# Setup of a fused two-layer kernel: the gate and up matrices loaded in halves, their magnitudes summed by ScalarE and VectorE together

## Chip, cores and metric

The kernel runs on 1 core of a Trainium2 chip. The metric is the device time of one execution in microseconds (us). Three runs of the kernel before took 925.95 us in the median (924.07 to 929.5).

## What is computed

The reference is two layers of a gated block on x (32 x 64 tokens of 512 channels, float32), each with an attention and a feed-forward part (FFN). The part that matters here is the weights of the first FFN, which are rounded to -1, 0 or 1 by the mean magnitude of the whole matrix:

```python
def bitlinear(x, w, scale):
    w_mean = jnp.mean(jnp.abs(w))
    w_q = jnp.clip(jnp.round(w / (w_mean + EPS)), -1.0, 1.0)
    w_eff = w_q * w_mean * scale
    return jnp.einsum('...i,oi->...o', x, w_eff)

x = x + tanh(g_xattn[0]) * L0_xattn(layernorm(x), ctx_4096, ...)
x = x + tanh(g_ffn[0]) * L0_ffn(layernorm(x), w_gate, w_up, w_down, ...)
x = x + tanh(g_xattn[1]) * L1_xattn(layernorm(x), ctx_4096, ...)
x = x + tanh(g_ffn[1]) * L1_ffn(layernorm(x), codebooks, ...)
```

w_gate and w_up have 1376 rows of 512, w_down 512 rows of 1376. No element of a matrix can be rounded before the magnitudes of all its elements are summed.

## The kernel before, in words

`flamingo` runs blocks one after the other: a setup (`prepare`), the first attention, the first FFN, the second attention, the second FFN. The engines meet at the end of each block, so the first attention starts when the last engine is through with the setup. The change touches the setup alone.

**Loads.** All large loads of the setup are issued by SyncE (SP), in order, into one queue: x in four DMAs, the gate matrix, two tiles of the context, the up matrix, the down matrix in four DMAs. `FirstFfnRaw.load` (L72 to L80) loads gate and up as [128 partitions, 11 chunks, 512]: one DMA for the 10 full chunks (L75) and one, the tail, for the last 96 rows (L76). Both count on one semaphore, 16 each.

**The chain of one matrix.** (1) ScalarE (ACT) sums the magnitudes: `abs_sums` (L184 to L193), for gate and up over the 10 full chunks in one instruction of 5120 columns and over the tail in one of 512, for down in four of 1376. Each is an ACTIVATE with an accumulated output and a short read-out of the accumulator. It waits for the matrix' whole semaphore (32). (2) TensorE (PE) adds over the partitions with a matmul against ones: `total` (L231 to L233), which waits for ScalarE's sums. (3) VectorE (DVE) makes the mean and its reciprocal from it, in four small steps, and then rounds the matrix in parts of 2560, 2560 and 512 columns, two instructions each: `make_ternary` (L283 to L298). (4) PE transposes the rounded matrix in groups of up to four 128 x 128 blocks: `turn` (L235 to L243). (5) ScalarE copies each group out of PSUM with a Sign: `copies` (L195 to L200). In the down matrix VectorE takes every second group (L335).

**Order on each engine, written out by hand.** ACT: the square root of the norm, sums of gate, tanh of the gates, the block-diagonal queries QD of the first attention (L209), copies of groups 0 to 3, sums of up, the masked keys KM (L216, which needs the key product that PE makes at L260), copies 4 to 7, sums 0 and 1 of down, copies 8 to 10, sums 2 and 3 of down, the values (L223), all copies of up and down. PE: the query product (L255), total of gate, turns 0 to 3, the key product (L260), turns 4 to 7, total of up, turns 8 to 10, the value product (L265), total of down, the other turns. DVE: statistics of x, the norm's constants, the copies and products up to L321, then `make_ternary` of gate, of up, two small products, `make_ternary` of down, its copies. GpSimd (POOL) clears buffers and builds masks; it clears the tile of the sums first of all.

Of the kernel before, what the change touches and what calls it, by code (L numbers as in the profile page):

```python
# [8 lines left out]
ALU = mybir.AluOpType  # L9
ACT = mybir.ActivationFunctionType  # L10
AX = mybir.AxisListType

P = 128
B, S, D = 32, 64, 512
N = B * S // P
BPT = P // S
KD = D // P
# [4 lines left out]
FF = 1376  # L22
FJ = (FF + P - 1) // P
FR = FF - (FJ - 1) * P
# [39 lines left out]
class FirstFfnRaw:  # L64


    def __init__(self, nc, c):
        sb = lambda n, s, dt=F32: c.enter_context(nc.sbuf_tensor("w0_" + n, s, dt))
        self.gate, self.up, self.down = sb("raw_gate", [P, FJ, D]), sb("raw_up", [P, FJ, D]), sb("raw_down", [P, KD, FF])
        self.loaded = [[c.enter_context(nc.semaphore(f"w0_raw_loaded{w}_{k}")) for k in range(1 if w < 2 else KD)] for w in range(3)]  # L70

    def load(self, sp, io, w):  # L72
        if w < 2:
            dst, src = (self.gate, self.up)[w], io[("L0_ffn_w_gate", "L0_ffn_w_up")[w]]
            sp.dma_start(dst[:, 0:FJ - 1, :], src[0:(FJ - 1) * P, :].rearrange("(j p) k -> p j k", p=P)).then_inc(self.loaded[w][0], 16)  # L75
            sp.dma_start(dst[0:FR, FJ - 1, :], src[(FJ - 1) * P:FF, :]).then_inc(self.loaded[w][0], 16)  # L76
        else:
            src = io["L0_ffn_w_down"].rearrange("(o p) f -> o p f", p=P)
            for o in range(KD):
                sp.dma_start(self.down[:, o, :], src[o]).then_inc(self.loaded[2][o], 16)  # L80
# [5 lines left out]
def prepare(nc, io, sh, rw, a0):  # L86


    with ExitStack() as c:  # L89
        sb = lambda n, s, dt=F32: c.enter_context(nc.sbuf_tensor("w0_" + n, s, dt))  # L90
        sem = lambda n: c.enter_context(nc.semaphore("w0_" + n))
        raw = [r[:, :, :].rearrange("p a b -> p (a b)") for r in (rw.gate, rw.up, rw.down)]
# [12 lines left out]
            sem(n) for n in ("small_loaded", "small_turned", "spread", "xn_ready", "constants"))  # L105
        x_loaded = [sem(f"x_loaded{k}") for k in range(N // XT)]
        stat_ready, aggregated, std_ready, step = sem("stat_ready"), sem("aggregated"), sem("std_ready"), sem("vector_step")
        abs_summed, totals, scaled, ternary = sem("abs_summed"), sem("totals"), sem("scaled"), sem("ternary")
        transposed, copied_act, copied_dve, gates = sem("transposed"), sem("copied_act"), sem("copied_dve"), sem("gates")
        block = c.enter_context(nc.Block())  # L110

        whole = [(P, 0, (FJ - 1) * D), (FR, (FJ - 1) * D, D)]
        summed = [whole, whole, [(P, o * FF, FF) for o in range(KD)]]
        HALF = (FJ - 1) // 2
        by_rows = [(P, 0, HALF * D), (P, HALF * D, HALF * D), (FR, (FJ - 1) * D, D)]
        parts = [by_rows, by_rows, summed[2]]
        first_part = [0, 3, 6, 10]

        groups = []
        for w, dst in enumerate((sh.gateT, sh.upT)):  # L120
            for j in range(FJ):
                n = P if j < FJ - 1 else FR
# [53 lines left out]
        @block.scalar  # L176
        def _(act):
            a0.load(act, io)
            act.wait_ge(aggregated, N)
            act.activation(std[:, :], mv[:, :, 1], ACT.Sqrt, bias=sh.eps[:, :]).then_inc(std_ready, 1)  # L180
            act.wait_ge(constants, 7)
            n = 0

            def abs_sums(w, ks=None):  # L184
                nonlocal n
                for k, (rows, at, cols) in enumerate(summed[w]):
                    if ks is None or k in ks:
                        act.wait_ge(rw.loaded[w][k if w == 2 else 0], 16 if w == 2 else 32)
                        if n:
                            act.wait_ge(abs_summed, n)  # L190
                        act.activation(trash[:, :] if w == 2 else tern[w][0:rows, at:at + cols], raw[w][0:rows, at:at + cols], ACT.Abs,
                                       accum_out=sums[0:rows, w, k:k + 1]).then_inc(abs_summed, 1)
                        n += 1  # L193

            def copies(gs):  # L195
                for g in gs:
                    if not on_vector(g):
                        _, w, at, rows, cols, dst = groups[g]
                        act.wait_ge(transposed, g + 1)
                        act.activation(dst, pT[g % 4][0:cols, 0:len(at), 0:rows], ACT.Sign).then_inc(copied_act, 1)  # L200

            abs_sums(0)
            act.wait_ge(spread, 1)
            act.activation(sh.tanh_g[:, :], gates_in[:, :], ACT.Tanh).then_inc(gates, 1)
            act.wait_ge(a0.padded, 5)
            act.wait_ge(a0.q_done, 1)
            for h in range(Q4):
                rows = slice(TB * h, TB * h + TB)
                i = act.activation(a0.QD[rows, 0, :, h, :], pA[rows, :].rearrange("p (t c) -> p t c", t=NT),  # L209
                                   ACT.Identity, bias=a0.bias[rows, 0:1])  # L210
            i.then_inc(a0.QD_ready, 1)
            copies(range(0, 4))
            abs_sums(1)
            act.wait_ge(a0.k_done, 1)
            for r in range(R4):
                i = act.activation(a0.KM[:, 0, r, LEFT:LEFT + D], pA[:, :], ACT.Identity, bias=a0.kb[:, r:r + 1], scale=a0.rmask[:, r:r + 1])  # L216
            i.then_inc(a0.KM_ready, 1)
            copies(range(4, 8))
            abs_sums(2, (0, 1))
            copies(range(8, FJ))  # L220
            abs_sums(2, (2, 3))
            act.wait_ge(a0.v_done, 1)
            act.activation(a0.v[:, LEFT:LEFT + D], pA[:, :], ACT.Identity, bias=a0.bias[:, 2:3]).then_inc(a0.v_copied, 1)  # L223
            copies(range(FJ, 2 * FJ))
            copies(range(2 * FJ, len(groups)))

        @block.tensor
        def _(pe):
            pe.wait_ge(constants, 7)

            def total(w):  # L231
                pe.wait_ge(abs_summed, sum(len(p) for p in summed[:w + 1]))
                pe.matmul(pS[w][:, 12:16], sh.ones[:, :], sums[:, w, :], start=True, stop=True).then_inc(totals, 1)  # L233

            def turn(gs):  # L235
                for g in gs:
                    part, w, at, rows, cols, dst = groups[g]
                    pe.wait_ge(ternary, part + 1)
                    if g >= 4:
                        pe.wait_ge(copied_dve if on_vector(g - 4) else copied_act, before(g - 4))  # L240
                    for k in range(len(at)):
                        mm = pe.transpose(pT[g % 4][0:cols, k, 0:rows], tern[w][0:rows, at[k]:at[k] + cols], sh.identb[0:rows, 0:rows])
                    mm.then_inc(transposed, 1)  # L243

            pe.wait_ge(small_loaded, 16 * 5)
            pe.wait_ge(a0.loaded, a0.loads)
            pe.matmul(pB[:, 0:7], sh.ones[:, :], gates_row[:, :], start=True, stop=False, skip_group_check=True)
            pe.matmul(pB[:, 7:11], a0.bias_row[:, :], sh.ident[0:4, 0:4], start=False, stop=True, skip_group_check=True).then_inc(small_turned, 1)
            pe.wait_ge(a0.w_sorted, 1)
            for w in range(4):  # L250
                mm = pe.transpose(pA[:, w * P:(w + 1) * P], a0.wsort[:, :] if w == 3 else a0.wnat[:, w, :], sh.ident[:, :])
            mm.then_inc(a0.w_turned, 1)
            pe.wait_ge(a0.w_ready, 1)
            pe.wait_ge(xn_ready, 1)
            pe.matmul(pA[:, :], a0.wT[:, 0, :], a0.xn[:, 0, :], start=True, stop=True).then_inc(a0.q_done, 1)  # L255
            total(0)
            turn(range(0, 4))
            pe.wait_ge(a0.QD_ready, 1)
            pe.wait_ge(a0.ctx_loaded[0], 32)
            pe.matmul(pA[:, :], a0.wT[:, 1, :], a0.ctx[:, 0, :], start=True, stop=True).then_inc(a0.k_done, 1)  # L260
            turn(range(4, 8))
            total(1)
            turn(range(8, FJ))
            pe.wait_ge(a0.KM_ready, 1)
            pe.matmul(pA[:, :], a0.wT[:, 2, :], a0.ctx[:, 0, :], start=True, stop=True).then_inc(a0.v_done, 1)  # L265
            total(2)
            turn(range(FJ, len(groups)))

        @block.vector
        def _(dve):  # L270
            st = Steps(dve, step, 0, 0)

            def stats(n):
# [6 lines left out]
                dve.wait_ge(stat_ready, n * XT + XT)  # L280
                dve.bn_aggr(mv[:, n * XT + XT - 1, :], sh.stats[:, n * XT + XT - 1, :]).then_inc(aggregated, 1)

            def make_ternary(w):  # L283
                dve.wait_ge(totals, w + 1)
                mean = sh.wmean[:, w:w + 1]
# [6 lines left out]
                for k, (rows, at, cols) in enumerate(parts[w]):  # L292
                    here = slice(at, at + cols)
                    n = first_part[w] + k
# [24 lines left out]
            dve.tensor_copy(a0.wT[:, :, :].rearrange("p w n -> p (w n)"), pA[:, :]).then_inc(a0.w_ready, 1)  # L319
            dve.wait_ge(spread, 1)  # L320
            dve.tensor_scalar(a0.kb[:, :], a0.rmask[:, :], a0.bias[:, 1:2], None, ALU.mult)  # L321
            make_ternary(0)
            make_ternary(1)
            dve.wait_ge(gates, 1)
            dve.tensor_tensor(a0.gbo[:, :], a0.bias[:, 3:4], sh.tanh_g[:, 0:1], ALU.mult)
# [1515 lines left out]
```

## Time and profile before

| what | value |
|---|---|
| median of 3 runs | 925.95 us |
| the profiled execution's own time | 926.92 us |
| its span | 925.2 us |
| mean granted TensorE clock | 0.942 of full |
| PE busy | 795.1 us (86%) |
| DVE busy | 721.9 us (78%) |
| ACT busy | 586.7 us (63%) |
| the block of the setup | the first 68.5 us of the span |

Times in the trace's rows are us from the start of the span. The busy shares are those of the whole span; the setup is short beside it and has a pattern of its own. In the rows, "idle before <-releaser" is what the engine waited for just ahead of the instruction. A duration given with "x4" covers four instructions merged into one row. SPq, ACTq and POOLq are the issues of DMAs on those engines' queues, and their length is the time the engine took to issue them, not the time of the transfer.

### The profile page before, as it was taken

Reading aid. Unit: us, or ns where it says so; the run is one execution under the profiler, and the core shown is the slowest. Engines: PE = TensorE matmul, PEld = TensorE weight load, DVE = VectorE, ACT = ScalarE, POOL = GpSimd, SP = SyncE. Lnnn points to the kernel's source line nnn. Section 1 sums busy time; section 2 is a strip of 40 time slices with the busy share of each in tenths; the row PEclk is TensorE's granted clock in tenths of the full one; section 3 lists DMA queues with packets and bytes.
Section 4 is the critical chain, followed back from the end, with each engine's and each line's share of the span. In section 5 each row is a group of like instructions: output and inputs, shape, how many; then the busy total and the mean of one; then the engine's idle time right before and its main releaser. Section 6 shows DMA issues by size and latency. Waiting matters only on the chain. (4 is left out here: it accounts for less than half of the span.)

```text
span 925.2 us, 17665 instructions
## 1 busy us (share of the span) xinstructions
PE 795.1 (86%) x6401; PEld 586.2 (63%) x6416; DVE 721.9 (78%) x1403; ACT 586.7 (63%) x1135; POOL 108.7 (12%) x121
## 2 busy tenths in 40 slices
PE   0368999999999996299999758999999999958997
PEld 0246777776777775156556446777777777637876
DVE  6466688888888878779999768988888788845678
ACT  0875687877878775478888625575665756633430
POOL 5004422332242231000000010000000000000000
PEclk9969999999999997599999978999999999977999
DMA  8700000000000000140000051000000000000004
GB/s 305 269 1 23 13 13 24 12 11 23 11 11 11 12 2 1 63 78 1 0 0 0 1 103 56 12 12 24 11 12 22 11 23 1 1 1 1 0 1 182
DMA packets 20143, 31.45 MB, mean 34 GB/s; under 512 B 5184, under 2 KB 6336, under 8 KB 20096
## 3 DMA queue, kind: packets, MB, share of 16 engines
q1 hardware_dynamic: 19600, 30.76, 11.2%
q8 instruction: 28, 0.46, 0.2%
q14 instruction: 19, 0.16, 0.1%
q10 hardware_dynamic: 336, 0.07, 0.0%
q0 software_dynamic: 160, 0.00, 0.0%
HBM read 26.63 MB, written 4.19 MB: 33 GB/s over the span
## 5 line engine op out<-in xcount | busy, mean ns | idle before, releaser
L492 PE MATMUL a_pM<-a_KM,a_QD 128*128 128x192 f32 x512 | 115.1, 348 | 1.6 <-PEq L89 1.1
L665 DVE TENSOR_REDUCE a_nmax<-a_pM 128x8 fp32r<-128x384 f32 x128 | 69.3, 542 | 59.1 <-PE a_pM L494 58.9
L479 POOL TENSOR_TENSOR a_VM<-a_vT,ones 32x544 f32<-32x544 f32 x64 | 87.2, 1362 | 190.2 <-PE a_pY L517 125.1
L517 PEld LDWEIGHTS a_pY<-a_ET,a_VM 128*64 128x64 f32 x2176 | 74.2, 141 | 47.7 <-issue 46.8
L492 PEld LDWEIGHTS a_pM<-a_KM,a_QD 128*128 128x128 f32 x512 | 83.1, 191 | 15.6 <-issue 9.5
L568 ACT ACTIVATE a_E<-a_pM 128x384 f32<-128x384 f32 x128 | 62.9, 492 | 43.8 <-PE a_pM L501 43.0
L517 PE MATMUL a_pY<-a_ET,a_VM 128*64 128x48 f32 (+2 forms) x2176 | 87.1, 228 | 0.6 <-ACT a_yraw L593 0.6
L673 DVE STREAM_TRANSPOSE a_ET<-a_E 128x1024 f32<-128x1024 f32 x64 | 78.1, 1221 | 0.0
L1186 PE MATMUL a_pX<-a_xT,a_wq 128*128 128x128 f32 x512 | 67.7, 287 | 0.0
L1186 PEld LDWEIGHTS a_pX<-a_xT,a_wq 128*128 128x128 f32 x512 | 62.0, 198 | 4.2 <-DVE a_xT L1370 0.9
L1430 DVE TENSOR_REDUCE a_nmax<-a_pM 128x8 f32<-128x512 f32 x64 | 41.2, 686 | 29.0 <-PE a_pM L1190 29.0
L501 PE MATMUL a_pM<-a_nmax,a_identR 128*128 128x384 f32 x128 | 58.8, 459 | 2.4 <-DVE a_nmax L665 2.4
L683 DVE RECIPROCAL a_rec<-a_den 128x128 f32<-128x128 f32 x64 | 58.7, 923 | 0.3 <-ACT a_den L582 0.3
L1385 DVE RECIPROCAL a_rec<-a_den 128x512 f32<-128x512 f32 x16 | 53.4, 3338 | 1.7 <-ACT a_den L1299 1.7
L605 ACT ACTIVATE a_QD<-a_pP,a_bias 32x512 f32<-32x512 f32 x60 | 40.7, 678 | 22.1 <-PE a_pP L537 21.3
L792 PE MATMUL f_pG<-f0w,f_xqT 128*128 128x344 bf16 x256 | 49.2, 316 | 4.7 <-DVE f_inter L877 3.4
L1291 ACT ACTIVATE a_E<-a_pE 128x512 f32<-128x512 f32 x64 | 34.7, 595 | 25.3 <-PE a_pE L1167 25.3
L1299 ACT ACTIVATE a_den<-a_pY 32x256 f32<-32x256 f32 x128 | 48.1, 376 | 1.5
L792 PE MATMUL f_pU<-f0w,f_xqT 128*128 128x344 bf16 x256 | 48.8, 314 | 0.0
L1298 ACT ACTIVATE a_yraw<-a_pY 32x256 f32<-32x256 f32 x128 | 47.7, 373 | 1.5
L877 DVE TENSOR_TENSOR f_inter<-f_pU,f_r 128x344 f32<-128x344 f32 x64 | 32.7, 510 | 15.6 <-ACT f_r L833 15.3
L615 ACT ACTIVATE a_KM<-a_pP,a_kb,a_rmask 128x512 f32<-128x512 f32 x60 | 43.5, 781 | 0.4
(321 smaller groups left out, 1740.0 us busy)
## 6 DMA issues: line engine op xcount, KB each, us to landing
a_ctx<-in_ctx SPq DMA_DIRECT2D x32, 256.0 KB
x<-in_x SPq DMA_DIRECT2D x4, 1024.0 KB, 9.6
out<-x SPq DMA_DIRECT2D x16, 256.0 KB, 2.0
w_raw_down<-in_L_ffn_w_down SPq DMA_DIRECT2D x4, 688.0 KB, 14.1
w_raw_gate<-in_L_ffn_w_gate SPq DMA_DIRECT2D x1, 2560.0 KB, 18.8
w_raw_up<-in_L_ffn_w_up SPq DMA_DIRECT2D x1, 2560.0 KB, 17.6
f0w<-in_L_ffn_codes SPq DMA_DIRECT2D x4, 512.0 KB, 9.1
a_wq_in<-in_L_xattn_Wq SPq DMA_DIRECT2D x1, 1024.0 KB, 5.6
```

The source lines that it names most:

```text
L479: pool.tensor_tensor(VM[rows, a, :, :, 0, n, :], vT[rows, :, :, :], ones, ALU.mult).then_inc(spread, 1)
L492: pe.matmul(p[:, i, :, :], QD[:, a, t, :, :].rearrange("p n t -> p (n t)"), KM[:, a, :, TB * t:TB * t + W0], start=(i == 0), stop=False, s ...
L501: pe.matmul(pM[m % NBM][:, :, :, :].rearrange("p i r c -> p (i r) c"), identR[:, :], row, start=False, stop=True, skip_group_check=True).t ...
L517: mm = pe.matmul(pY[a][r // 2][rows, lo:hi], VM[:, a, j, r, :, :, :].rearrange("p e n d -> p (e n d)"), ET[:, r, at:at + hi - lo], start=( ...
L568: act.activation(dst, pM[m % NBM][:, :, :, :], ACT.Exp, scale=HD0 ** -0.5).then_inc(exped, 1)
L665: dve.tensor_reduce(nmax[:, m, :], pM[m % NBM][:, :, :, :].rearrange("p i r c -> p (i r) c"), AX.X, ALU.max, negate=True).then_inc(maxed, 1)
L673: dve.transpose(ET[:, :, part], E[:, :, part]).then_inc(flipped, 1)
L683: dve.reciprocal(rec[:, part], den[:, part]).then_inc(inverted, 1)
L792: mm = pe.matmul(p[:, :], xqT[:, b, k, :], w[:, k, ch * FC:(ch + 1) * FC], start=(k == 0), stop=(k == KD - 1))
L1186: mm = pe.matmul(pX[:, g, :], wq[:, k, g, :], xT[:, k, :], start=(k == 0), stop=(k == KD - 1))
L1299: i = act.activation(den[mine, b, :, :], pY[at + 32:at + 64, b, kp // 2, :, :], ACT.Copy)
L1385: dve.reciprocal(rec[:, :, :, :], den[:, :, :, :]).then_inc(inverted, 1)
```

## The change

Gate and up are each loaded with three DMAs in place of two: chunks 0 to 4, chunks 5 to 9, the tail of 96 rows. The first half has a semaphore of its own; the second half and the tail share the other. ScalarE sums the magnitudes of the first half (2560 columns) and of the tail (512), VectorE those of the second half, with one TENSOR_REDUCE that takes absolute values. VectorE's sum of gate stands ahead of `make_ternary(0)`, that of up between `make_ternary(0)` and `make_ternary(1)`. PE's total of gate and up waits for both engines. The down matrix is loaded and summed as before. The number of sums that the total adds (a tile of [128, 4] per matrix, cleared at the start) has room for the third.

```diff
-            sp.dma_start(dst[:, 0:FJ - 1, :], src[0:(FJ - 1) * P, :].rearrange("(j p) k -> p j k", p=P)).then_inc(self.loaded[w][0], 16)
-            sp.dma_start(dst[0:FR, FJ - 1, :], src[(FJ - 1) * P:FF, :]).then_inc(self.loaded[w][0], 16)
+            half = (FJ - 1) // 2
+            for n in range(2):
+                rows = slice(n * half, n * half + half)
+                sp.dma_start(dst[:, rows, :], src[n * half * P:(n + 1) * half * P, :].rearrange("(j p) k -> p j k", p=P)).then_inc(self.loaded[w][n], 16)
+            sp.dma_start(dst[0:FR, FJ - 1, :], src[(FJ - 1) * P:FF, :]).then_inc(self.loaded[w][1], 16)
...
-            def abs_sums(w, ks=None):
+            def abs_sums(w, ks):
                 nonlocal n
-                for k, (rows, at, cols) in enumerate(summed[w]):
-                    if ks is None or k in ks:
-                        act.wait_ge(rw.loaded[w][k if w == 2 else 0], 16 if w == 2 else 32)
+                for k, (rows, at, cols) in enumerate(parts[w]):
+                    if k in ks:
+                        act.wait_ge(rw.loaded[w][k if w == 2 else min(k, 1)], 32 if w < 2 and k else 16)
...
-            abs_sums(0)
+            abs_sums(0, (0, 2))
...
-            abs_sums(1)
+            abs_sums(1, (0, 2))
...
             def total(w):
-                pe.wait_ge(abs_summed, sum(len(p) for p in summed[:w + 1]))
+                pe.wait_ge(abs_summed, (2, 4, 8)[w])
+                if w < 2:
+                    pe.wait_ge(vector_summed, w + 1)
...
+            def second_half_sum(w):
+                rows, at, cols = parts[w][1]
+                dve.wait_ge(rw.loaded[w][1], 32)
+                dve.tensor_reduce(sums[0:rows, w, 1:2], raw[w][0:rows, at:at + cols], AX.X, ALU.add,
+                                  apply_absolute_value=True).then_inc(vector_summed, 1)
...
+            dve.wait_ge(constants, 1)
+            second_half_sum(0)
             make_ternary(0)
+            second_half_sum(1)
             make_ternary(1)
```

## Rows read from the trace of the kernel before

The columns of the windows are: the window, its us, busy us (and instructions) of PE, PEld, DVE, ACT and POOL, granted TensorE clock, mean busy share of the DMA engines, GB/s.

**Rows 1.** Busy time by window, from the gate's landing to its total

```profile
25.30:31.40 6.10, 1.73 (x4) 0.50 (x2) 0.03 (x1) 5.98 (x5) 0.00 (x0) 1.00 1.04 388
```

**Rows 2.** Timeline of the gate stage: start us, us, engine, instruction, idle before

```profile
25.31 4.47 ACT L191 ACTIVATE w_tern<-w_raw_gate 128x5120 bf16<-128x5120 f32 x1 [5.40 <-DMA w_raw_gate<-in_L_ffn_w_gate]
...
29.97 0.63 ACT L191 ACTIVATE w_tern<-w_raw_gate 96x512 bf16<-96x512 f32 x1
...
30.74 0.59 PE L233 MATMUL pS<-w_sums,ones 128*128 128x4 f32 x2 [4.30 <-ACT w_tern L191]
31.37 0.16 DVE L286 TENSOR_REDUCE w_tot<-pS 128x1 f32<-128x4 f32 x1 [6.92 <-PE pS L233]
...
32.14 1.55 DVE L295 TENSOR_SCALAR w_raw_gate<-w_raw_gate,w_inv 128x2560 f32<-128x2560 f32 x1
...
35.92 2.06 ACT L200 ACTIVATE f0w<-pT 128x512 bf16<-128x512 bf16 x4 [1.07 <-PE pT L242]
```

**Rows 3.** Timeline of the up stage

```profile
36.96 2.02 PE L260 MATMUL pA<-a_ctx,a_wT 128*128 128x512 f32 x2
...
38.01 4.47 ACT L191 ACTIVATE w_tern<-w_raw_up 128x5120 bf16<-128x5120 f32 x1
...
38.77 1.53 PE L242 MATMUL pT<-identb,w_tern 128*128 128x128 bf16 x16
...
43.29 2.75 ACT L216 ACTIVATE a_KM<-pA,a_kb,a_rmask 128x512 f32<-128x512 f32 x4
...
44.07 0.16 DVE L286 TENSOR_REDUCE w_tot<-pS 128x1 f32<-128x4 f32 x1 [5.01 <-PE pS L233]
```

**Rows 4.** Timeline: the down stage's total, and the first issue of the next block

```profile
55.73 0.16 DVE L286 TENSOR_REDUCE w_tot<-pS 128x1 f32<-128x4 f32 x1 [3.71 <-PE pS L233]
...
68.51 0.36 SPq L461 DMA_DIRECT2D a_ctx<-in_ctx  x1
```

**Rows 5.** Groups of VectorE by line and form: busy us, mean ns

```profile
L883 DVE TENSOR_REDUCE f_amax<-f_inter 128x1 f32<-128x344 f32 x64 | 31.9, 499 | 0.0
...
L972 DVE TENSOR_REDUCE q_asum<-q_centred 128x1 f32<-128x512 f32 x5 | 3.4, 680 | 0.0
```

**Rows 6.** SyncE's queue in the timeline: start of an issue, its length

```profile
4.97 2.48 SPq L75 DMA_DIRECT2D w_raw_gate<-in_L_ffn_w_gate  x1
7.49 6.76 SPq L76 DMA_DIRECT2D w_raw_gate<-in_L_ffn_w_gate  x1
...
16.31 7.00 SPq L76 DMA_DIRECT2D w_raw_up<-in_L_ffn_w_up  x1
23.35 3.84 SPq L80 DMA_DIRECT2D w_raw_down<-in_L_ffn_w_down  x4
```

**Rows 7.** DMA issues: KB each, us from issue to landing

```profile
w_raw_gate<-in_L_ffn_w_gate SPq DMA_DIRECT2D x1, 2560.0 KB, 18.8
...
w_raw_gate<-in_L_ffn_w_gate SPq DMA_DIRECT2D x1, 192.0 KB, 17.7
w_raw_up<-in_L_ffn_w_up SPq DMA_DIRECT2D x1, 192.0 KB, 18.5
```

**Rows 8.** The down matrix' tile: its four loads, from issue to landing

```profile
DMA to landing us min/median/max: 12.9/14.1/15.7
```

**Rows 9.** Windows while x and the gate are loaded

```profile
14.00:16.00 2.00, 0.13 (x1) 0.04 (x1) 2.00 (x8) 0.00 (x0) 1.39 (x8) 1.00 1.05 390
...
22.00:24.00 2.00, 0.21 (x1) 0.00 (x0) 1.86 (x7) 0.00 (x0) 0.00 (x0) 1.00 1.07 266
```

**Rows 10.** Windows at the start of the first attention

```profile
68.40:72.20 3.80, 3.49 (x8) 2.32 (x9) 0.56 (x1) 0.00 (x0) 3.68 (x3) 0.50 0.23 69
72.20:90.00 17.80, 14.04 (x77) 10.23 (x75) 13.79 (x17) 11.09 (x20) 8.10 (x5) 0.95 0.04 16
```

**Rows 11.** Timeline of PE there: the same four matmuls, early and later

```profile
72.15 1.49 PE L492 MATMUL a_pM<-a_KM,a_QD 128*128 128x192 f32 x4
...
78.57 0.81 PE L492 MATMUL a_pM<-a_KM,a_QD 128*128 128x192 f32 x4
```

More of the change, by code:

```diff
@@ L69, in __init__ @@
         self.gate, self.up, self.down = sb("raw_gate", [P, FJ, D]), sb("raw_up", [P, FJ, D]), sb("raw_down", [P, KD, FF])
-        self.loaded = [[c.enter_context(nc.semaphore(f"w0_raw_loaded{w}_{k}")) for k in range(1 if w < 2 else KD)] for w in range(3)]
+        self.loaded = [[c.enter_context(nc.semaphore(f"w0_raw_loaded{w}_{k}")) for k in range(2 if w < 2 else KD)] for w in range(3)]
     def load(self, sp, io, w):
@@ L107, in prepare @@
         stat_ready, aggregated, std_ready, step = sem("stat_ready"), sem("aggregated"), sem("std_ready"), sem("vector_step")
-        abs_summed, totals, scaled, ternary = sem("abs_summed"), sem("totals"), sem("scaled"), sem("ternary")
+        abs_summed, vector_summed, totals, scaled, ternary = sem("abs_summed"), sem("vector_summed"), sem("totals"), sem("scaled"), sem("ternary")
         transposed, copied_act, copied_dve, gates = sem("transposed"), sem("copied_act"), sem("copied_dve"), sem("gates")
         block = c.enter_context(nc.Block())
-        whole = [(P, 0, (FJ - 1) * D), (FR, (FJ - 1) * D, D)]
-        summed = [whole, whole, [(P, o * FF, FF) for o in range(KD)]]
         HALF = (FJ - 1) // 2
         by_rows = [(P, 0, HALF * D), (P, HALF * D, HALF * D), (FR, (FJ - 1) * D, D)]
-        parts = [by_rows, by_rows, summed[2]]
+        parts = [by_rows, by_rows, [(P, o * FF, FF) for o in range(KD)]]
         first_part = [0, 3, 6, 10]
```

## The prediction

> **What bounds the setup now.** I read the timeline of the first 68.5 us, because the setup is one block and the next begins only behind its last instruction [rows 4]. The busy shares of the page say nothing of it. Then I followed who waits for whom. In the gate stage one engine works: between 25.3 and 31.4 us ACT is busy 5.98 of 6.10 us, DVE 0.03 [rows 1]. The chain is: the gate's last bytes land at 7.49 + 17.7 = 25.2 us [rows 6, 7]; ACT, idle until then, starts at 25.31 and sums 5120 and then 512 columns; PE starts its total at 30.74, having waited for ACT; DVE reads it at 31.37 after 6.92 us of idleness [rows 2]. So the sum takes 30.74 - 25.31 = 5.43 us from landing to total, all of it on the path.
>
> From there the path goes DVE (rounding), PE (transposes), ACT, whose copies of groups 0 to 3 start at 35.92, having waited for PE [rows 2], and end at 37.98. From 38.01 on ACT itself is the path: the sums of up last until KM starts at 43.29, 5.28 us, and DVE sits idle for 5.01 us until 44.07 [rows 3]. Behind KM, ACT's list goes straight on (copies, sums of down) to down's total, which DVE reads at 55.73 after waiting 3.71 us for it [rows 4]. Behind that come rounding and transposes, then the end: the next block's first issue is at 68.51 [rows 4]. A microsecond taken out of ACT's sums of gate or of up should thus take one off the start of the first attention, and nothing later in the kernel refers to absolute time.
>
> **The change, part by part.**
>
> *DVE's sum of 2560 columns.* The trace has no such length. The same operation (absolute sum, float32, one result per partition) takes 680 ns for 512 columns, and a maximum 499 ns for 344 [rows 5]; the slope is 181 / 168 = 1.08 ns a column, so 2560 cost 0.68 + 2048 x 0.00108 = 2.89 us. Bounds: below, 1.55 us, which DVE needs for a multiplication over 2560 columns of this very tile [rows 2]; above, five sums of 512, 3.40 us. I take 2.87, near the first, since the row of 512 is the same operation; both ends stay for the range.
>
> *ACT's sum of half the columns.* 5120 columns take 4.47 us, 512 take 0.63 [rows 2]: 0.833 ns a column. 2560 fewer save 2.13 us, and the half takes 2.34.
>
> *Gate stage.* The first half lands at the latest with the old big load, 4.97 + 18.8 = 23.8 us [rows 6, 7]; by the stream's rate, 1.31 MB at 390 GB/s [rows 9] earlier, at 20.4. Even by the late figure ACT is through with half and tail (tail from 26.3 at worst, 0.63 for it, and of the two read-outs with their hand-overs, 0.33 in all, a part) by 27.2. DVE, free since 31.37 - 6.92 = 24.45 [rows 2], starts at the landing, 25.3, and ends at 28.17. PE's total starts at 28.2 in place of 30.74. **Gain 2.54 us**; Late next, in this stage, is DVE's sum.
>
> *Up stage.* ACT's copies of groups 0 to 3 end at 35.44. Its sums of up then take 5.28 - 2.13 = 3.15 us and end at 38.6. The data are there: the last of up lands at 16.31 + 18.5 = 34.8 [rows 6, 7]. KM needs the key product, which ended at 38.98 [rows 3] and moves with the gate stage to 36.4, so KM starts at 38.6 in place of 43.29: **2.13 us more**, 4.67 us in all. DVE finishes gate's rounding at 39.06 - 2.54 = 36.5 (it was idle 5.01 before 44.07), sums up until 39.4, and PE's total follows at once; PE's transposes of groups 4 to 7 stand ahead of it and ended at 40.3, now 37.8 [rows 3]. So DVE begins up's steps at 40.05 in place of 44.07, and gets to down's 4.0 us earlier, at 52.02 - 4.0 = 48.0. DVE reads down's total at 55.73 - 4.67 = 51.1, so the DVE time added lies in its old idleness: of 3.71 us of wait about 3.0 remain. That is the cover; without it 2.87 us would stand on the path.
>
> *Down stage.* KM (2.75 us) and the copies of groups 4 to 7 (2.06, as groups 0 to 3 [rows 2, 3]) stand ahead of down's first sum, so ACT wants it at 38.6 + 4.8 = 43.4. Down's DMAs are issued by 27.2 [rows 6] and land at most 15.7 us later [rows 8], 42.9 for the last. No new wait.
>
> *Issues.* SP issues two DMAs more, one for gate and one for up. The two old L76 issues stood 6.76 and 7.00 us [rows 6], with the queue full of data; an issue of 0.6 us more ahead of them fits in. At 14.3, when SP was free again, the gate was still 10.9 us from landing, so the stream does not run dry. Cost nothing; bounds under the first rival. The added waits on PE and DVE are on semaphores that the chain above already contains; behind PE's wait at the gate stand only the gate's own turns, and ACT's QD needs nothing of them.
>
> *Sum.* 2.54 + 2.13 = 4.67 us, say 4.7. The profiled execution took 926.92 us (span 925.2), 1.0 more than the median; it would become 922.2 (span 920.5), and the median of 925.95 would become **921.3**. With the sum at its bounds (3.40 and 1.55 us) the gain is 4.1 to 6.0.
>
> **Rivals.**
>
> *1. The extra DMA delays the landing.* If each boundary between DMAs stalls the stream, the gate's last byte comes later and both sums with it. For: around the boundary of gate's big load and tail the rate falls to 266 GB/s from 390 [rows 9], a loss of 0.64 us in that window, and tail and big load land 1.4 us apart for 192 KB. Against: inside x's four DMAs, with boundaries of the same full-partition kind, the rate in the window of 14 to 16 us is 390. Taking 0.6 to 1.4 us, the time would be 921.9 to 922.7; up's stage isn't touched, its data have time. The Trainium skill, page "DMA: Bandwidth & Descriptors", section "Anatomy of one DMA", gives about 2.0 us as the fixed part of each DMA (fitted on another issue path); were it serial here, an estimate from that page alone would be a gain 2.0 us smaller, 923.3. By that rule four x loads would leave gaps in the stream, and the row at 14 to 16 us shows none. Chance 0.13.
>
> *2. The transfer of down becomes the bound.* ACT wants it at 43.4, its last landing was bounded at 42.9 above; if the added issues push SP's stands and the down loads 2 to 3 us later, ACT waits in the down stage and the gain is about 2.2: 923.7. Against: the queue always holds a backlog. Chance 0.05.
>
> *3. Slower: TensorE's clock.* Before the block's end PE waits a lot, and at the start of the first attention the granted clock is 0.50, that is 1.2 GHz, and 0.95 in the 18 us behind [rows 10]. The same four matmuls take 1.49 us early and 0.81 later [rows 11], so in a stretch bound by PE every us at the low level loses 0.46. If the shifted pattern keeps the clock low longer after the barrier, 10.2 us of it take the whole gain and from 20.4 us on the kernel is over 0.5% slower; 22 us would give 921.3 + 10.1 = 931.4. For: low-level stretches come and go in the setup. Against: PE's own work is unchanged and its gaps get shorter. Chance 0.05.
>
> *4. More gain.* DVE's sum runs at the pace of the multiplication (6.0 us of gain, 920.0), or the clock comes back earlier: at the start of the attention up to 3.8 us at the low level [rows 10] hold 1.7 us. Together about 919. Chance 0.07.
>
> **How the numbers follow.** My forecast, both cuts paying, has 0.70, with 919.9 to 922.7 as its own range. About 0.5% (4.6 us) is what a measurement can tell from no change, and the forecast of 4.7 stands on that line: slightly over half of its 0.70 goes to faster (0.37), 0.33 to the same. Rival 1 and 2 (0.18) are the same, rival 4 (0.07) faster, rival 3 (0.05) slower. Faster 0.44, same 0.51, slower 0.05. The range is 918.5 to 924.3: it holds the forecast, rivals 1, 2 and 4 and the repeat of runs that lay 5 us apart for one kernel, and leaves rival 3 and the outer ends of the others.
>
> **What would show it.** The gate's last landing at 25.2; a DVE sum of 2.9 us starting there; PE's total near 28.2; DVE, not ACT, as its releaser; KM at about 38.6; DVE's reading of down's total at about 51.1; the first issue of the next block near 63.8 (68.51 before). I am wrong in the cost if DVE's sum is over 3.4 us, wrong in the load if the landing is past 25.9, wrong in the chain if the block's end moves by much less than KM's start, and wrong about what follows if the end of the span moves by something else than the end of the setup.

## The result, and the profile after

The changed kernel took 921.38 us in the median of 15 runs (918.78 to 924.84), the kernel before, run beside it, 926.04 us (923.63 to 929.73). The ratio is 0.9954 with a 95% interval of 0.9942 to 0.9966: 3.1 to 5.4 us less. The profiled execution has a span of 920.8 us against 925.2, with a granted clock of 0.941 against 0.942.

The setup tells it more sharply than the total. This is its timeline after the change (start, us, engine, instruction, idle before), at the places of [rows 2], [rows 3] and [rows 4]:

```profile
19.62 2.34 ACT L192 ACTIVATE w_tern<-w_raw_gate 128x2560 bf16<-128x2560 f32 x1
...
24.54 0.63 ACT L192 ACTIVATE w_tern<-w_raw_gate 96x512 bf16<-96x512 f32 x1 [2.50 <-DMA w_raw_gate<-in_L_ffn_w_gate]
24.62 2.82 DVE L289 TENSOR_REDUCE w_sums<-w_raw_gate 128x1 f32<-128x2560 f32 x1 [0.56 <-DMA w_raw_gate<-in_L_ffn_w_gate]
...
27.59 0.56 PE L236 MATMUL pS<-w_sums,ones 128*128 128x4 f32 x2 [1.54 <-DVE w_sums L289]
28.19 0.16 DVE L295 TENSOR_REDUCE w_tot<-pS 128x1 f32<-128x4 f32 x1 [0.74 <-PE pS L236]
...
32.74 2.07 ACT L201 ACTIVATE f0w<-pT 128x512 bf16<-128x512 bf16 x4 [3.31 <-PE pT L245]
...
34.83 2.34 ACT L192 ACTIVATE w_tern<-w_raw_up 128x2560 bf16<-128x2560 f32 x1
...
35.80 2.81 DVE L289 TENSOR_REDUCE w_sums<-w_raw_up 128x1 f32<-128x2560 f32 x1
...
37.98 2.76 ACT L217 ACTIVATE a_KM<-pA,a_kb,a_rmask 128x512 f32<-128x512 f32 x4
...
38.76 0.35 PE L236 MATMUL pS<-w_sums,ones 128*128 128x4 f32 x2 [1.28 <-DVE w_sums L289]
39.15 0.16 DVE L295 TENSOR_REDUCE w_tot<-pS 128x1 f32<-128x4 f32 x1 [0.54 <-PE pS L236]
...
42.54 1.37 ACT L192 ACTIVATE w_trash<-w_raw_down 128x1376 bf16<-128x1376 f32 x1
...
50.43 0.16 DVE L295 TENSOR_REDUCE w_tot<-pS 128x1 f32<-128x4 f32 x1 [3.33 <-PE pS L236]
...
63.21 0.36 SPq L473 DMA_DIRECT2D a_ctx<-in_ctx  x1
```

Read it from the gate's landing, since that comes at 24.54 here and at 25.31 before, and a stage can't be compared by its absolute time. PE's total of gate now starts 3.05 us after ACT's first sum behind the landing (2.97 after DVE's, which starts 0.08 later), where it took 5.43 [rows 2], and its releaser is DVE, not ACT. To DVE's reading of that total it is 28.19 - 24.54 = 3.65 us, and 31.37 - 25.31 = 6.06 before: 2.41 us less. From DVE's reading of the total to ACT's first copies it is 4.55 us in both. In the up stage ACT comes from its first sum to KM in 3.15 us, where it took 5.28 [rows 3]: 2.13 us less. From DVE's reading of down's total (50.43) to the next block's first issue it is 12.78 us, and 12.78 before [rows 4]. DVE still waits 3.33 us ahead of down's total (3.71 before): the 2.81 us of its new sum lie in what was idle. From ACT's first instruction at the landing to the next block it is 38.67 us, 43.20 before: **4.53 us of gain in the chain**.

SyncE's queue, at the place of [rows 6]:

```profile
4.74 5.57 SPq L78 DMA_DIRECT2D w_raw_gate<-in_L_ffn_w_gate  x2
10.36 3.33 SPq L79 DMA_DIRECT2D w_raw_gate<-in_L_ffn_w_gate  x1
...
17.61 5.81 SPq L79 DMA_DIRECT2D w_raw_up<-in_L_ffn_w_up  x1
23.46 0.70 SPq L83 DMA_DIRECT2D w_raw_down<-in_L_ffn_w_down  x1
```

The stand of SP on the gate's tail was 6.76 us and is 3.33; the issues of the two halves take 5.57 us together, where that of the one large load took 2.48. SP turns to the down matrix at 23.46 as against 23.35: the two issues more cost the queue nothing.

The windows of [rows 9], after the change:

```profile
18.00:20.00 2.00, 0.00 (x0) 0.00 (x0) 1.86 (x13) 0.69 (x2) 0.00 (x0) 1.00 1.05 389
...
22.00:24.00 2.00, 0.02 (x1) 0.02 (x1) 1.93 (x6) 0.05 (x1) 0.00 (x0) 1.00 1.05 296
```

ACT starts on the first half at 19.62, right behind its square root (19.22 and 0.31 us long), so the half had landed by then and the boundary between the halves lies at or before that time. The rate stays at 389 GB/s from 18 to 20 us, and is 383 from 16 to 18. The dip at the tail is there as before, 296 GB/s in place of 266.

Behind the setup the two executions run 857.6 us (after, 920.8 - 63.21) and 856.7 us (before). The 4.4 us between the two spans are thus 0.77 of an earlier landing and 4.53 of the chain, less 0.9 given back behind it. Nothing shows the earlier landing to be the change's doing: with gate in halves it came at 25.19 and 25.24 in experiments 4 and 7. It can be seen already in x, which stands ahead of gate in the queue. DVE's second wait for a part of x ends at 11.35 before and at 10.95 after:

```profile
11.35 1.29 DVE L276 BATCH_NORM_STATS2 stats<-x 128x6 f32<-128x512 f32 x2 [0.57 <-DMA x<-in_x]
```

```profile
10.95 1.29 DVE L279 BATCH_NORM_STATS2 stats<-x 128x6 f32<-128x512 f32 x2 [0.41 <-DMA x<-in_x]
```

At the start of the first attention the clock of this execution is what it was [rows 10]:

```profile
63.10:66.90 3.80, 3.50 (x8) 2.31 (x9) 0.56 (x1) 0.00 (x0) 3.69 (x3) 0.50 0.22 69
66.90:84.70 17.80, 14.03 (x78) 10.24 (x77) 13.79 (x17) 11.38 (x20) 8.11 (x5) 0.97 0.05 16
```

### The profile page after: what moved, and what is told of

It is laid out like the page before. It is cut to its first block and busy times, and to the rows that moved or that the text cites. A ratio compares the mean times of both kernels' runs of the same rounds, so it can differ in the third digit from the quotient of the medians.

```text
span 920.8 us, 17672 instructions
## 1 busy us (share of the span) xinstructions
PE 797.0 (87%) x6401; PEld 587.7 (64%) x6416; DVE 726.4 (79%) x1405; ACT 583.0 (63%) x1135; POOL 108.9 (12%) x121
```

## Experiments

**What was to be told apart.** My theory: dividing the sums between two engines pays, 2.5 us in the gate stage and 2.1 in the up stage, and the time follows one to one because the setup is one chain. Rivals: the load in halves pays (ACT sums the first half while the second is on its way); the added DMA costs something at the landing; DVE's new work is itself on the path in the up stage. All edits are made to the changed kernel. "The chain" is the time from the first sum released by the gate's last landing to the next block's first issue, in one profiled execution each. Times are medians, with their ratio to the kernel before, run beside them: 925.86 us in the median for experiments 1, 2, 4 and 5, 925.45 for the others.

**1. Whole loads, divided sums.**

```diff
-            half = (FJ - 1) // 2
-            for n in range(2):
-                rows = slice(n * half, n * half + half)
-                sp.dma_start(dst[:, rows, :], src[n * half * P:(n + 1) * half * P, :].rearrange("(j p) k -> p j k", p=P)).then_inc(self.loaded[w][n], 16)
+            sp.dma_start(dst[:, 0:FJ - 1, :], src[0:(FJ - 1) * P, :].rearrange("(j p) k -> p j k", p=P)).then_inc(self.loaded[w][1], 16)
...
-                        act.wait_ge(rw.loaded[w][k if w == 2 else min(k, 1)], 32 if w < 2 and k else 16)
+                        act.wait_ge(rw.loaded[w][k if w == 2 else 1], 32 if w < 2 else 16)
```

> The sums are divided as in the change, but gate and up are loaded whole again (one DMA for the ten chunks, one for the tail), so that both engines start at the last landing. If dividing the sums is what pays: ACT's 2.34 + 0.63 us and two read-outs, 3.4 us, now end 0.55 us behind DVE's 2.82 us sum; the total of gate comes 0.5 to 0.6 us later than in the changed kernel, nothing changes in the up stage, the next block's first issue comes about 0.6 us later than 63.2 and the time is about 921.9 us. If the early landing of the first half is what pays: ACT's 2.34 us count in full, 923.9 us. If the extra DMA costs something at the landing (0.6 us or more), that comes back here and the time is 921.3 or less.

Measured: 921.62 us, ratio 0.9951 (0.9932 to 0.997). The timeline of this kernel:

```profile
24.59 2.34 ACT L189 ACTIVATE w_tern<-w_raw_gate 128x2560 bf16<-128x2560 f32 x1 [4.88 <-DMA w_raw_gate<-in_L_ffn_w_gate]
24.60 2.82 DVE L286 TENSOR_REDUCE w_sums<-w_raw_gate 128x1 f32<-128x2560 f32 x1 [0.37 <-DMA w_raw_gate<-in_L_ffn_w_gate]
...
27.88 0.59 PE L233 MATMUL pS<-w_sums,ones 128*128 128x4 f32 x2 [1.65 <-ACT w_tern L189]
28.51 0.16 DVE L292 TENSOR_REDUCE w_tot<-pS 128x1 f32<-128x4 f32 x1 [1.09 <-PE pS L233]
...
50.76 0.16 DVE L292 TENSOR_REDUCE w_tot<-pS 128x1 f32<-128x4 f32 x1 [3.33 <-PE pS L233]
...
63.12 0.36 SPq L470 DMA_DIRECT2D a_ctx<-in_ctx  x1
```

DVE reads the total of gate 28.51 - 24.59 = 3.92 us behind the landing, against 3.65 with halves, and ACT is the releaser of PE's total again. So beside divided sums the load in halves is worth 0.27 us, which no timing here could tell (921.62 against 921.38). The expectation said 0.5 to 0.6. It took ACT's way to PE's total as 3.4 us, and 3.29 were measured; and it took DVE's as the bare sum of 2.82, where with halves the start 0.08 us behind ACT's and 0.15 us from the sum's end to PE come on top. The next block doesn't come later for it: from down's total to its first issue it is 12.36 us here and 12.78 in the changed kernel. The granted clock of that stretch differs, first in this kernel, then in the changed one:

```profile
50.70:63.10 12.40, 8.61 (x89) 6.94 (x86) 10.19 (x21) 8.81 (x18) 0.00 (x0) 0.78 0.01 1
```

```profile
50.40:63.20 12.80, 9.22 (x88) 8.00 (x86) 10.19 (x21) 8.92 (x18) 0.00 (x0) 0.63 0.01 1
```

With 0.78 against 0.63 granted, PE is busy 0.6 us less with the same transposes. In the other eight profiled executions this stretch takes 12.70 to 12.78 us with 0.63 to 0.68 granted. That the clock shortened it here fits these rows; no experiment set the clock.

**2. Loads in halves, all sums on ACT.**

```diff
-            abs_sums(0, (0, 2))
+            abs_sums(0, (0, 1, 2))
...
-            abs_sums(1, (0, 2))
+            abs_sums(1, (0, 1, 2))
...
-            second_half_sum(0)
...
-            second_half_sum(1)
```

PE's totals wait for ACT's sums alone.

> Loads in halves as in the change, but ACT sums all three parts of both matrices and DVE none. If dividing the sums pays: in the gate stage ACT has the second half and the tail left at the landing, 3.4 us in place of 5.4, a gain of 2.0; in the up stage its sums take 5.3 + 0.3 us for one more instruction, so 2.4 us of the change's gain there are lost. The next block's first issue comes at about 66.2 to 66.8 us and the time is about 924.3. If loading in halves is what pays, the time stays near 921.4.

Measured: 923.94 us, ratio 0.9978 (0.9963 to 0.9994). Its landing, the reading of gate's total, and the next block:

```profile
24.65 2.34 ACT L192 ACTIVATE w_tern<-w_raw_gate 128x2560 bf16<-128x2560 f32 x1 [2.36 <-DMA w_raw_gate<-in_L_ffn_w_gate]
...
28.65 0.16 DVE L293 TENSOR_REDUCE w_tot<-pS 128x1 f32<-128x4 f32 x1 [4.42 <-PE pS L234]
...
66.17 0.36 SPq L469 DMA_DIRECT2D a_ctx<-in_ctx  x1
```

The chain takes 41.52 us, 1.68 less than before and 2.85 more than in the changed kernel. In the gate stage the load in halves pays although ACT does every sum, since the first half's sum no longer stands behind the landing. The four kernels together, us from the gate's landing to DVE's reading of its total:

| | ten chunks in one DMA | two halves |
|---|---|---|
| ACT sums everything | 6.06 | 4.00 |
| ACT and DVE divide the sum | 3.92 | 3.65 |

Each of the two cuts alone takes 2.1 us out of the gate stage, and both together 2.41. They are two ways of taking the same half sum of ACT from behind the landing, so they overlap. My theory was wrong to put the 2.5 us of this stage down to the division alone: with the load in halves, DVE's sum of gate adds 0.35. In the up stage ACT and DVE start their sums without waiting for data, loaded whole (experiment 1) or in halves, and there only the division pays.

**3. Gate divided, up not**: loads in halves, sums of up on ACT in three parts, `second_half_sum(1)` gone.

```diff
-            abs_sums(1, (0, 2))
+            abs_sums(1, (0, 1, 2))
...
-            second_half_sum(1)
```

> DVE shares the sum of gate alone; up is loaded in halves, but ACT sums its three parts, and DVE's sum of up is gone. If the two stages' gains add up: the gate stage as in the changed kernel (total of gate 3.0 us behind the landing), the up stage 5.5 us from ACT's first sum to KM in place of 3.15, so from the gate's landing to the next block's first issue 38.6 + 2.4 = 41.0 us (43.2 before, 38.6 changed), and 923.8 us. If the gate's share alone carried the gain, 38.6 and 921.4.

Measured: 923.07 us, ratio 0.997 (0.9954 to 0.9986). The chain takes 65.78 - 24.61 = 41.17 us. Its up stage and the next block:

```profile
34.90 2.34 ACT L192 ACTIVATE w_tern<-w_raw_up 128x2560 bf16<-128x2560 f32 x1
...
37.41 2.34 ACT L192 ACTIVATE w_tern<-w_raw_up 128x2560 bf16<-128x2560 f32 x1
...
39.94 0.63 ACT L192 ACTIVATE w_tern<-w_raw_up 96x512 bf16<-96x512 f32 x1
...
40.56 2.76 ACT L217 ACTIVATE a_KM<-pA,a_kb,a_rmask 128x512 f32<-128x512 f32 x4
...
65.78 0.36 SPq L472 DMA_DIRECT2D a_ctx<-in_ctx  x1
```

From the first sum to KM it is 5.66 us, against 3.15. The changed kernel's chain is 2.50 us shorter than this one's; 0.38 of that is the cost of a third instruction (5.66 - 5.28), and 2.12 what dividing up's sum gains over the kernel before. The stages add.

**4. The gate's sum on DVE twice.**

```diff
                 dve.wait_ge(rw.loaded[w][1], 32)
+                if w == 0:
+                    st.done(dve.tensor_reduce(tot[0:rows, 2:3], raw[w][0:rows, at:at + cols], AX.X, ALU.add,
+                                              apply_absolute_value=True))
```

> DVE sums the second half of gate twice, once into a scratch element. If DVE's gate sum is the path there, the next block's first issue moves by one sum and its wait, 2.9 us, to about 66.1 and the time to 924.3. If ACT or the landing sets the total, it moves by under 1 us. If the high cost of a sum were hidden, 0.

Measured: 923.74 us, ratio 0.9972 (0.9957 to 0.9987). Landing, second sum and next block:

```profile
25.19 0.63 ACT L192 ACTIVATE w_tern<-w_raw_gate 96x512 bf16<-96x512 f32 x1 [2.81 <-DMA w_raw_gate<-in_L_ffn_w_gate]
...
28.12 2.82 DVE L292 TENSOR_REDUCE w_sums<-w_raw_gate 128x1 f32<-128x2560 f32 x1
...
66.70 0.36 SPq L476 DMA_DIRECT2D a_ctx<-in_ctx  x1
```

The chain is 41.51 us, 2.84 more than in the changed kernel, for a sum of 2.82. In the changed kernel's gate stage DVE's sum is thus the path, one to one.

**5. Up's sum on DVE twice**: the same edit for the other matrix.

```diff
+                if w == 1:
+                    st.done(dve.tensor_reduce(tot[0:rows, 2:3], raw[w][0:rows, at:at + cols], AX.X, ALU.add,
+                                              apply_absolute_value=True))
```

> DVE sums the second half of up twice. If the added DVE work of the up stage lies in DVE's old idleness (3.33 us of wait left ahead of down's total), a further 2.9 us fit in: the next block's first issue stays at 63.2 within 0.1 us, the wait ahead of down's total shrinks to about 0.5 us, 921.4 us. If that sum is on the path: 924.3.

Measured: 920.87 us, ratio 0.9953 (0.9936 to 0.997). The two sums, the total of up, and the wait ahead of down's total:

```profile
35.95 2.81 DVE L290 TENSOR_REDUCE w_tot<-w_raw_up 128x1 f32<-128x2560 f32 x1
...
38.79 2.82 DVE L292 TENSOR_REDUCE w_sums<-w_raw_up 128x1 f32<-128x2560 f32 x1
...
42.36 0.16 DVE L298 TENSOR_REDUCE w_tot<-pS 128x1 f32<-128x4 f32 x1 [0.74 <-PE pS L236]
...
50.58 0.16 DVE L298 TENSOR_REDUCE w_tot<-pS 128x1 f32<-128x4 f32 x1 [0.26 <-PE pS L236]
```

The wait shrinks from 3.33 to 0.26 us, and down's total is read 25.88 us after the landing, 25.89 in the changed kernel. The added sum costs nothing, and nearly all the cover is then used.

**6. A smaller share for DVE in the gate.** Gate loaded in 5, 2 and 3 chunks and the tail; ACT sums 5 and 2 chunks ahead of the landing, DVE the last 3.

```diff
+        pieces = [[(P, 0, 5 * D), (P, 5 * D, 2 * D), (P, 7 * D, 3 * D), (FR, (FJ - 1) * D, D)], by_rows, parts[2]]
...
-            half = (FJ - 1) // 2
-            for n in range(2):
-                rows = slice(n * half, n * half + half)
...
+            ends = ((0, 5, 7, 10), (0, 5, 10))[w]
+            for n, (j0, j1) in enumerate(zip(ends, ends[1:])):
...
-            abs_sums(0, (0, 2))
+            abs_sums(0, (0, 1, 3))
```

> Gate is loaded in 5, 2 and 3 chunks and the tail; ACT sums the first 5, the next 2 (ahead of the last landing, where it sat idle for 2.5 us) and the tail, DVE only the last 3 chunks, 1536 columns. By the sum of 2560 columns (2.82 us) and that of 512 (0.68), 1536 cost 1.75 us: the total of gate comes 1.07 us earlier, from the gate's landing to the next block's first issue 37.5 us in place of 38.6, 920.3 us. If a further DMA in the gate costs at the landing, or ACT's two-chunk sum ends behind the landing, the gain is under 0.5 us.

Measured: 920.07 us, ratio 0.9933 (0.9915 to 0.9952). Its timeline at the landing:

```profile
22.39 1.06 ACT L192 ACTIVATE w_tern<-w_raw_gate 128x1024 bf16<-128x1024 f32 x1
...
24.79 0.63 ACT L192 ACTIVATE w_tern<-w_raw_gate 96x512 bf16<-96x512 f32 x1 [1.25 <-DMA w_raw_gate<-in_L_ffn_w_gate]
24.87 1.75 DVE L290 TENSOR_REDUCE w_sums<-w_raw_gate 128x1 f32<-128x1536 f32 x1 [0.56 <-DMA w_raw_gate<-in_L_ffn_w_gate]
...
26.77 0.56 PE L236 MATMUL pS<-w_sums,ones 128*128 128x4 f32 x2 [0.46 <-DVE w_sums L290]
...
62.37 0.36 SPq L474 DMA_DIRECT2D a_ctx<-in_ctx  x1
```

ACT's second sum ends well before the landing, DVE's takes 1.75 us, and the chain 37.58 us, 1.09 less than in the changed kernel. The ratio, from six runs, lies under the changed kernel's, but the two intervals overlap. In this execution something else differs too, the clock at the start of the first attention:

```profile
62.26:66.06 3.80, 3.49 (x19) 2.85 (x19) 1.11 (x2) 1.46 (x3) 3.68 (x3) 1.00 0.23 69
```

PE is granted the full clock there, where the kernels before and after had 0.50. The same is seen in the profiled executions of experiments 3, 5 and 8. A copy of DVE in the first attention (into a_VM) starts 6.4 us behind the block's first issue in these four, against 8.3 us in the changed kernel and 8.1 to 8.6 in all the other six. That is about 1.9 us outside the setup. Whether a kernel's shape or chance decides it, one profiled execution of each can't say.

**7. One of down's sums on DVE.**

```diff
-            abs_sums(2, (2, 3))
+            abs_sums(2, (2,))
...
+            dve.wait_ge(rw.loaded[2][3], 16)
+            dve.tensor_reduce(sums[:, 2, 3:4], raw[2][:, 3 * FF:4 * FF], AX.X, ALU.add,
+                              apply_absolute_value=True).then_inc(vector_summed, 1)
             make_ternary(2)
```

> The changed kernel, and the fourth of down's sums (1376 columns) goes from ACT to DVE, where it stands behind the rounding of up in the 3.33 us of idleness. ACT saves 1.54 us; DVE, idle from 47.1, needs 1.6 (1376 columns at the pace of 2560 in 2.82 us, with its start) and ends at 48.7, so DVE is late, not ACT, and the total of down comes 1.1 us earlier: from the landing to the next block's first issue 37.5 us, 920.3 us. If DVE's idleness there is not usable (down landed late, or the block's end set by something else), 38.6 and 921.4.

Measured: 921.84 us, ratio 0.9952 (0.9935 to 0.9968). The trace shows the forecast chain and the median doesn't show the forecast time. In the timeline:

```profile
20.30 2.34 ACT L192 ACTIVATE w_tern<-w_raw_gate 128x2560 bf16<-128x2560 f32 x1 [0.29 <-DMA w_raw_gate<-in_L_ffn_w_gate]
...
25.24 0.63 ACT L192 ACTIVATE w_tern<-w_raw_gate 96x512 bf16<-96x512 f32 x1 [2.51 <-DMA w_raw_gate<-in_L_ffn_w_gate]
...
47.72 1.58 DVE L340 TENSOR_REDUCE w_sums<-w_raw_down 128x1 f32<-128x1376 f32 x1
...
49.44 0.56 PE L235 MATMUL pS<-w_sums,ones 128*128 128x4 f32 x2 [4.10 <-DVE w_sums L340]
...
62.82 0.36 SPq L475 DMA_DIRECT2D a_ctx<-in_ctx  x1
```

DVE's sum of down starts without a wait, DVE releases PE, and the chain is 62.82 - 25.24 = 37.58 us, 1.09 less than in the changed kernel. The interval of the ratio, 3.0 to 6.0 us under the kernel before, holds both 4.5 and 5.6, so the timing can't tell whether the 1.1 us reach the end.

**8. Both**, the edits of experiments 6 and 7 in one kernel.

> The two changes of e6_gate_balance and e7_down_share together. They lie in different stages of one chain, so they should add: 36.4 us from the gate's landing to the next block's first issue, 919.2 us. If one hides the other, 37.5 and 920.3.

Measured: 919.91 us, ratio 0.9931 (0.9909 to 0.9953), the lowest median of the study, from six runs. The chain is 61.66 - 25.15 = 36.51 us, 2.16 less than in the changed kernel: the two add in the trace. Against experiment 6 the 0.16 us of its median are nothing that can be told.

## Why the prediction was right, point by point

**The sum.** Forecast were 4.67 us and 921.3; the chain gave 4.53 and the median 921.38. The up stage was sized at 2.13 and gave 5.28 - 3.15 = 2.13. The gate stage was sized at 2.54, up to the start of PE's total, and gave 5.43 - 3.05 = 2.38. That step was 0.16 us too generous: DVE's sum was shorter than taken (2.82 us for 2.87, while the working's own slope gave 2.89), but it starts 0.08 us behind the landing that ACT sees and reaches PE 0.15 us after its end, where the sum had next to nothing for either.

The median within 0.1 us of the forecast is partly luck, since its interval is 3.1 to 5.4 us of gain. That the two spans differ by 4.4 us, near the forecast, is luck too. The prediction's own test, that the end of the span moves by what the end of the setup moves, isn't met by them: the setup ends 5.30 us earlier and the span 4.4. The difference of 0.9 us lies behind the setup, where the kernels are the same and executions differ by more than that.

**Who is late.** DVE in the gate stage (experiment 4, one to one), ACT in the up stage and on to down's total (experiment 3), with DVE's second sum in its old idleness (experiment 5). KM starts 5.31 us earlier and the block ends 5.30 earlier, so the chain behind KM moved whole, as the prediction asked. The cover was forecast at 3.0 us and measured at 3.33; of a second sum of 2.82 us it left 0.26.

**The first half's landing** was put at 20.4 us from the stream's rate, 4.8 ahead of the last one at 25.2. ACT found it landed at 19.62, but the whole stream came earlier in that execution. Where ACT did wait for the first half, the two landings lie 25.24 - 20.30 = 4.94 us (experiment 7), 4.79 (experiment 2) and 4.66 (experiment 3) apart, so the step was right to 0.2 us. What the halved load itself is worth, the prediction didn't ask. Beside divided sums it is 0.27 us, by itself about 2.1, so the gate's gain has two sufficient causes.

**Rival 1, a later landing through the added DMA**, didn't happen. The sum released by the gate's last landing starts at 25.31 before, at 24.59 with whole loads in experiment 1, and between 24.54 and 25.24 in the eight executions with gate in halves or in thirds: both ends turn up whatever the form of the load. The spread is there before gate's data come: DVE's second wait for x ends at 11.35 to 11.41 us in the four executions whose gate lands at 25.15 or later, and at 10.93 to 11.21 in the six whose gate lands by 24.79. The prediction's case against this rival rested on the window of 14 to 16 us alone, which need not hold a boundary between DMAs (the last part of x lands 12.8 us behind its issue, at about 16.7). All five windows from 12 to 22 us of the kernel before carry 385 to 399 GB/s, and those of the changed kernel, with the halves' boundary, 383 to 389. The Trainium skill, page "DMA: Bandwidth & Descriptors", section "Anatomy of one DMA", says of DMAs issued from GpSimd that their fixed part is mostly completion latency. If that runs beside the next transfer, one more DMA in a full queue moves no landing, and these landings and rates agree with it.

**Rival 2, a wait for down**, didn't happen either: SP turns to down 0.1 us later than before, and ACT runs from the copies into down's first sum at 42.54 without a pause.

**Rival 3, the clock.** The mean granted clock is 0.941 against 0.942 and the windows at the block's start agree between these two executions, so nothing shows that the change moved it. It does set how far one execution says anything about 1 us. Of the 15 runs of the changed kernel, those granted 0.941 took 922.5 to 924.8 us and those granted 0.949 918.8 to 921.7; and behind the setup, where all kernels are the same, the ten profiled executions take between 854.2 us (experiment 5, clock 0.951) and 860.5 us (experiment 1, clock 0.941).

**Rival 4, more gain.** DVE's sum took 2.82 us, not the multiplication's 1.55. The other half of the rival, the clock back earlier at the start of the attention, was sized at 1.7 us. It isn't seen in the changed kernel's profiled execution, but it is in four of the eight experiments', where it is worth about 1.9 us in that stretch. Over the rest of the kernel other differences cover it: behind the setup these four run 854.2, 855.1, 858.7 and 859.3 us, the other six 856.7 to 860.5.

**The line of 0.5%.** The measured gain, 0.46%, lies just under it, as the forecast lay just over. The interval is 0.34% to 0.58% and has the line inside, so this measurement doesn't decide between faster and the same by that line, while slower is excluded.

## What to carry to other kernels

Where one engine sums and another sits idle, divide the sum by what each has to do behind the last landing, not by halves of the data: the engine that was idle before the landing takes what is already there. Here that is worth 1.1 us more in the trace (experiment 6), and the idleness left ahead of down's total another 1.1 there (experiment 7). Ask also whether a load in parts does the same without a second engine: in the gate stage it nearly did (experiment 2). For an effect of a few microseconds in a block that ends with all engines meeting, measure the stage in the trace from the landing that starts it to the next block's first instruction. That repeats to 0.1 us when the clock of the stretch agrees (from down's total to the next block, eight of the ten executions took 12.77 or 12.78 us), where the medians of whole runs leave 1 us open.

## What the runs showed of the hardware

- An absolute sum on DVE takes 2.82 us for 2560 columns, 1.75 for 1536, 1.58 for 1376 and 0.68 for 512 [rows 5]: 1.05 us per 1000 columns and about 0.14 beside it. A multiplication over the same 2560 columns takes 1.55 [rows 2].
- The gate's last landing varies by 0.8 us between executions (24.54 to 25.31), a sixth of the change's gain in the chain. In these ten executions it goes with how early x lands and not with the number of DMAs that carry the gate (two, three or four).
- A stretch that waits for transposes by turns took 12.36 us with 0.78 of the clock granted, and 12.70 to 12.78 with 0.63 to 0.68.
- The start of the first attention ran at 0.50 of the clock in six of the ten executions and at 1.00 in four. A copy there starts 8.1 to 8.6 us behind the block's first issue in the former and 6.4 in the latter.
